# A second layer in blocks of 1024 rows, its epilogue on ScalarE and its row and head additions on GpSimd

### What does this kernel compute?

```python
h = relu(layernorm(x))
x = x + L0(h, adj)                              # first layer
h = relu(layernorm(x))
x = x + L1(h, adj)                              # second layer, the one that is changed

def L1(x, adj):                                 # x is h here
    x_norm = ln(x, g1, b1)
    mask = (adj > 0) | eye(n)
    for i in range(2):                          # heads
        h = x_norm @ ff0_w[i].T
        e = leaky_relu((h @ a_src[i])[:, None] + (h @ a_dst[i])[None, :])
        atten = softmax(where(mask, e, NEG), axis=1)
        att = ln(atten @ h + x, g2, b2)
        h_next = h_next + elu(att @ ff1_w[i].T) / 2
    return h_next
```

### Which lines change?

- The second layer takes 8 blocks of 1024 rows. A VectorE operation on weights covers 128 x 1024, and a key tile takes 48 matmuls. The 16 accumulators lie three to a bank in six banks. A mask load covers four key tiles of 1024 rows in place of eight of 512. The ring still has four buffers, now over the joint room of the first layer's two rings; within a row tile, TensorE reads the weights of neighbouring rows (every second float16, in place of every fourth).
- The row factors are computed once, transposed on TensorE, packed, stored to DRAM, and loaded by a broadcast DMA a block ahead, in place of a load, an exponential and a packing for each block.
- The epilogue: ScalarE scales the sums by tile, takes sums and sums of squares with its accumulating output, normalises, and makes the negative part of the ELU. GpSimd adds the rows of `h` for both heads in one operation, takes the power -0.5, and adds the two heads and the rows of `x`. VectorE keeps a reciprocal, two small operations and one ELU operation for each half of a block.

The diff, cut to its core (removed lines that stand in the kernel above are partly left out):

```diff
...
-LAG1 = 2
+UNR1 = 4
+TPB1 = 8
...
+    BLK1 = TPB1 * P
+    NB1 = N // BLK1
+    NQ1 = NT // UNR1
+    KT = K * TPB1
+    BANKS = (KT + 2) // 3
+    HALF = TPB1 // 2
...
+        p1 = ep_sb[:].rearrange("p (r k n) -> p r k n", r=PRING, k=K)
+        p1_half = ep_sb[:].bitcast(F16).rearrange("p (r k n h) -> p r k n h", r=PRING, k=K, h=2)
...
-        def acc1(k, t):
-            return acc[:, 2 * k + t // 2, (t % 2) * VW:(t % 2 + 1) * VW]
...
+        def acc1(i):
+            return acc[:, i // 3, (i % 3) * VW:(i % 3 + 1) * VW]
...
+            def load_mask1(b, q):
+                sp.dma_start_transpose(m_sb[:, ds(q % MBUF, 1)].rearrange("p m c n -> p (m c n)")
+                                       .rearrange("p (c n) -> p c n", n=BLK1),
+                                       mask_d[ds(b * BLK1, BLK1), ds(q * (UNR1 * P // 2), UNR1 * P // 2)])\
+                    .then_inc(mask_in, 16)
...
+            def load_weights(b):
+                pool.dma_start(w_pair[b % 2],
+                               w_d.rearrange("(o k c) n -> o k (c n)", o=1, k=K)[:, :, b * BLK1:(b + 1) * BLK1]
+                               .to_broadcast([P, K, BLK1])).then_inc(w_in[b % 2], 16)
...
+            pool.wait_ge(w_packed, 1)
+            pool.dma_start(w_d, w_words).then_inc(w_out, 16)
+            pool.wait_ge(w_out, 16)
+            load_weights(0)
+            load_weights(1)
...
+            for n in range(1, NB1 + 1):
+                if n + 1 < NB1:
+                    pool.wait_ge(p_made, S1 // 2 + n * NT)
+                    load_weights(n + 1)
+                pool.wait_ge(scaled_done, n * KT)
                 pool.wait_ge(h1_back, n * 16)
-                for k in range(K):
-                    pool.tensor_tensor(ta[:, k * TPB:(k + 1) * TPB], ta[:, k * TPB:(k + 1) * TPB], hb[:],
-                                       ALU.add).then_inc(att_done, 1)
-                pool.wait_ge(fs2_done, n * KT)
...
+                both = ta.rearrange("p (k t) d -> p k (t d)", k=K)
+                rows = hb1.rearrange("p (o t) d -> p o (t d)", o=1).to_broadcast([P, K, BLK1])
+                pool.tensor_tensor(both, both, rows, ALU.add).then_inc(att_done, 1)
+                if n < NB1:
+                    pool.wait_ge(att_done, n)
+                    load_h1(n)
+                pool.wait_ge(avar_done, n)
+                pool.tensor_tensor(arstd[:], avar[:], neg_half1[:], ALU.pow).then_inc(arstd_done, 1)
+                for i in range(2):
+                    m = 2 * (n - 1) + i + 1
+                    pool.wait_ge(elu_done, m)
+                    pool.tensor_tensor(esum, yexp[:, :, 0, :], yexp[:, :, 1, :], ALU.add).then_inc(esum_done, 1)
+                    pool.wait_ge(esum_done, m)
+                    if n > 1:
+                        pool.wait_ge(out_stored[i], (n - 1) * 16)
+                    pool.tensor_scalar(ob[i], esum, 1.0 / K, -1.0, ALU.mult, ALU.add).then_inc(mean_done, 1)
+                    pool.wait_ge(mean_done, m)
+                    pool.wait_ge(x1_back, n * 16)
+                    pool.tensor_tensor(ob[i], ob[i], xb1[:, i * HALF:(i + 1) * HALF, :], ALU.add).then_inc(ob_done, 1)
+                if n < NB1:
+                    pool.wait_ge(ob_done, 2 * n)
+                    load_x1(n)
+            for i in range(2):
+                pool.wait_ge(out_stored[i], NB1 * 16)
...
+            def sums1(n):
+                for i in range(BANKS):
+                    if i < BANKS - 1:
+                        act.wait_ge(bank_done, (n - 1) * (BANKS - 1) + i + 1)
+                    else:
+                        act.wait_ge(pv_done, S1 + n * NT)
+                    lo, hi = 3 * i, min(3 * i + 3, KT)
+                    act.copy(oc1_flat[:, lo * VW:hi * VW], acc[:, i, 0:(hi - lo) * VW]).then_inc(sums1_out, 1)
+            def att_sums(n):
+                act.wait_ge(sums1_out, n * BANKS)
+                act.wait_ge(rl1_done, n)
+                for i in range(KT):
+                    act.activation(ta[:, i, :], oc1[:, i, 0:D], ACT.Copy, scale=rl1[:, i:i + 1])\
+                        .then_inc(scaled_done, 1)
+                act.wait_ge(att_done, n)
+                for i in range(KT):
+                    act.activation(junk[:, i, :], ta[:, i, :], ACT.Copy, accum_out=asum[:, i:i + 1])\
+                        .then_inc(asum_done, 1)
+                act.wait_ge(asum_done, n * KT)
+                act.activation(amean[:], asum[:], ACT.Copy, scale=-1.0 / D).then_inc(amean_done, 1)
+                act.wait_ge(amean_done, n)
+                for i in range(KT):
+                    act.activation(junk[:, i, :], ta[:, i, :], ACT.Square, bias=amean[:, i:i + 1],
+                                   accum_out=asq[:, i:i + 1]).then_inc(asq_done, 1)
+            def att_norm(n):
+                act.wait_ge(ashift_done, n)
+                for i in range(KT):
+                    act.activation(ta[:, i, :], ta[:, i, :], ACT.Identity, bias=ashift[:, i:i + 1],
+                                   scale=arstd[:, i:i + 1]).then_inc(ln1_done, 1)
                 for k in range(K):
-                    normalised(lnT[:, k, :], aux[:, k, :], 2).then_inc(attT_done, 1)
-                act.wait_ge(ymin_done, n)
-                act.activation(yexp, ymin, ACT.Exp).then_inc(yexp_done, 1)
-                act.wait_ge(ob_done, n)
-                act.dma_start(out_t[:, ds((n - 1) * (TPB // 2), TPB // 2), :], two(ob)).then_inc(out_stored, 16)
-                wait_here(act, out_stored, n * 16)
-
-            w_block(0)
-            act.wait_ge(factors_done, 2 * K)
+                    act.wait_ge(attT_psum, (n - 1) * K + k + 1)
+                    normalised(lnT[:, k, :], aux[:, :, :].rearrange("p b n -> p (b n)"), 2).then_inc(attT_done, 1)
+            def elu_exp(n):
+                for i in range(2):
+                    m = 2 * (n - 1) + i + 1
+                    act.wait_ge(y_mm, m)
+                    act.activation(yexp.rearrange("p t k d -> p (t k d)"), aux[:, :, :].rearrange("p b n -> p (b n)"),
+                                   ACT.Relu, scale=-1.0).then_inc(yneg_done, 1)
+                    act.wait_ge(yneg_done, m)
+                    act.activation(yexp, yexp, ACT.Exp, scale=-1.0).then_inc(yexp_done, 1)
+                    act.wait_ge(ob_done, m)
+                    row = (n - 1) * BLK1 + i * HALF * P
+                    act.dma_start(out[row:row + HALF * P, :].rearrange("(t p) d -> p t d", p=P), ob[i])\
+                        .then_inc(out_stored[i], 16)
...
-            for n in range(1, NB - 1):
-                sums(n, 1)
-                w_block(n + 1)
-                ep1(n)
-            for n in (NB - 1, NB):
-                sums(n, 1)
-                ep1(n)
+            for n in range(1, NB1 + 1):
+                sums1(n)
+                att_sums(n)
+                att_norm(n)
+                elu_exp(n)
...
+            def pack_w():
+                dve.wait_ge(w_T, 1)
+                dve.tensor_scalar(w_half[:, 1], w_T_psum, WTOP, DOWN, ALU.min, ALU.mult).then_inc(w_hi, 1)
+                dve.wait_ge(w_hi, 1)
+                dve.scalar_tensor_tensor(out=w_half[:, 0], in0=w_T_psum, scalar=WTOP, in1=w_half[:, 1],
+                                         op0=ALU.min, op1=ALU.subtract).then_inc(w_packed, 1)
...
             def turn1(b, q):
-                for u in range(UNR):
-                    jt = q * UNR + u
+                for u in range(UNR1):
+                    jt = q * UNR1 + u
                     s = b * NT + jt + S1
                     if u == 0:
-                        dve.wait_ge(mask_in, (NB * NQ + b * NQ + q + 1) * 16)
+                        dve.wait_ge(mask_in, (NB * NQ + b * NQ1 + q + 1) * 16)
                     dve.wait_ge(pv_done, s - PRING + 1)
                     for k in range(K):
                         ins = dve.scalar_tensor_tensor(
-                            out=p_sb[:, u % PRING, k, :], in0=w_pair[:, k, :],
+                            out=p1[:, u, k, :], in0=w_pair[b % 2][:, k, :],
                             scalar=c_pair[:, k, ds(jt, 1)], in1=mask_at(q, u), op0=ALU.max, op1=ALU.mult)
                     ins.then_inc(p_made, 1)
...
+                dve.wait_ge(sums1_out, n * BANKS)
+                dve.reciprocal(rl1[:], oc1[:, :, D]).then_inc(rl1_done, 1)
+            def deviations1(n):
+                dve.wait_ge(asq_done, n * KT)
+                dve.tensor_scalar(avar[:], asq[:], 1.0 / D, LN_EPS, ALU.mult, ALU.add).then_inc(avar_done, 1)
+            def shifts1(n):
+                dve.wait_ge(arstd_done, n)
+                dve.tensor_tensor(ashift[:], amean[:], arstd[:], ALU.mult).then_inc(ashift_done, 1)
+            def elu_half(n, i):
+                m = 2 * (n - 1) + i + 1
+                dve.wait_ge(yexp_done, m)
+                flat = yexp.rearrange("p t k d -> p (t k d)")
+                dve.scalar_tensor_tensor(out=flat, in0=aux[:, :, :].rearrange("p b n -> p (b n)"), scalar=0.0, in1=flat,
```

(156 more changed lines are left out.)

217 lines of the change are left out of this document (59 added, 158 removed).

### What did one profiled run look like?

How to read it: one execution, slowest core, us unless ns; L and a number is a source line. 1 busy time by engine, 2 the same in 40 slices (tenths; PEclk the granted TensorE clock), 3 DMA queues, 4 the chain that set the end, 5 groups by cost and what they waited for, 6 DMA issues and landing times.

```text
span 3247.3 us, 96445 instructions
## 1 busy us (share of the span) xinstructions
PE 2952.4 (91%) x40715; PEld 2523.1 (78%) x40715; DVE 3021.4 (93%) x4100; ACT 1340.1 (41%) x1564; POOL 728.7 (22%) x611
## 2 busy tenths in 40 slices
PE   3999999999999999999589888998889988999887
PEld 3766667776666677676589888998889888998887
DVE  5899999999999999999799999999999999999997
ACT  6777777777777777777520000000000000000000
POOL 7033332223333322222001122011210112111220
PEclk9999999999999999999899999999999999999998
DMA  8777777788778777773122222222222222222220
GB/s 135 99 90 106 99 101 97 99 98 105 101 104 104 100 102 94 101 102 63 46 52 50 53 57 57 63 50 47 59 61 57 55 49 57 63 57 42 62 50 21
DMA packets 597706, 244.39 MB, mean 75 GB/s; under 512 B 545664, under 2 KB 558464, under 8 KB 597376
## 3 DMA queue, kind: packets, MB, share of 16 engines
q0 software_dynamic: 39424, 83.96, 23.5%
q1 hardware_dynamic: 538496, 138.71, 21.9%
q10 hardware_dynamic: 19456, 16.79, 2.0%
HBM read 293.87 MB, written 79.77 MB: 115 GB/s over the span
## 4 chain that ended last, share of the span: by engine, by line
DVE 49%; PE 39%; issue 4%; DMA 3%; ACT 2%; POOL 2%; SPq 0%; POOLq 0%; DVEq 0%; ACTq 0%
DVE p_sb L929 32%; PE acc L1071 13%; PE acc L1053 12%; PE acc L1039 11%; DVE p_sb L798 6%; DVE e_sb L808 6%; DMA m_sb<-mask_scratch 2%; DMA mask_scratch<-in_adj_dram 1%; DVE es L757 1%; ACT e_sb L626 1%; PE aux L1137 1%; PE aux L1120 1%; DVE v_raw L953 1%; DVE es L760 1%; DVE v L918 1%
## 5 line engine op out<-in xcount | busy, mean ns | idle before, releaser
L1071 PE MATMUL acc<-v,p_sb 128*128 128x129 f16 (+1 forms) x24576 | 1446.6, 220 | 169.9 <-DVE p_sb L929 168.2
L1071 PEld LDWEIGHTS acc<-v,p_sb 128*128 128x128 f16 x24576 | 1424.4, 114 | 190.4 <-DVE p_sb L929 179.9
L929 DVE SCALAR_TENSOR_TENSOR p_sb<-v_raw,xT_hi,m_sb 128x512 f32<-128x512 f32 x2048 | 1479.4, 797 | 21.6 <-PE acc L1071 21.0
L1053 PEld LDWEIGHTS acc<-v_raw,p_sb 128*128 128x128 f16 x12288 | 737.6, 98 | 192.9 <-issue 62.0
L1053 PE MATMUL acc<-v_raw,p_sb 128*128 128x129 f16 (+1 forms) x12288 | 794.1, 220 | 39.3 <-DVE p_sb L798 38.9
L808 DVE TENSOR_TENSOR e_sb<-e_sb,m_sb 128x1024 f32<-128x1024 f32 x512 | 672.1, 1313 | 128.1 <-ACT e_sb L626 125.7
L626 ACT ACTIVATE e_sb<-acc,beta_n,beta_s 128x1024 f32<-128x1024 f32 x512 | 617.1, 1205 | 251.6 <-PE acc L1039 223.3
L798 DVE TENSOR_TENSOR p_sb<-e_sb,p_sb 128x1024 f16<-128x1024 f32 x512 | 661.7, 1292 | 0.0
L634 ACT CAST p_sb<-e_sb 128x1024 f16<-128x1024 f32 x512 | 530.6, 1036 | 73.0 <-DVE e_sb L808 68.0
L1039 PE MATMUL acc<-xT_hi,xT_lo 128*128 128x512 f16 x1024 | 388.2, 379 | 0.0
L1039 PE MATMUL acc<-xT_lo,xT_hi 128*128 128x512 f16 x1024 | 388.1, 379 | 0.0
(11 more groups left out here) (133 smaller groups left out, 1250.3 us busy)
## 6 DMA issues: line engine op xcount, KB each, us to landing
mask_scratch<-in_adj_dram POOLq DMA_DIRECT2D x64, 1024.0 KB, 15.3
v_raw<-src_scratch ACTq DMA_DIRECT2D x16, 512.0 KB, 4.4
v<-in_x_dram SPq DMA_DIRECT2D x8, 512.0 KB, 6.3
m_sb<-mask_scratch SPq DMA_TRANSPOSE x256, 4.2
xb<-in_x_dram ACTq DMA_DIRECT2D x16, 256.0 KB, 7.6
x_scratch<-xb POOLq DMA_DIRECT2D x16, 256.0 KB, 2.7
h_scratch<-hb POOLq DMA_DIRECT2D x16, 256.0 KB, 3.5
xb<-x_scratch POOLq DMA_DIRECT2D x16, 256.0 KB, 3.4
```

The lines of the kernel that those rows point to most:

```text
L929: ins = dve.scalar_tensor_tensor(out=p_sb[:, u % PRING, k, :], in0=w_pair[:, k, :], scalar=c_pair[:, k, ds(jt, 1)], in1=mask_at(q, u), op0 ...
L1053: ins = pe.matmul(acc0(t), tile_columns(p_16[:, r, wh, s * BLK:(s + 1) * BLK], t), v0[:, ds((q * UNR + u) * (2 * VP) + vh * VP, VW)], star ...
L1071: ins = pe.matmul(acc1(k, t), p_half[:, u % PRING, k, :, 1 - wh] .rearrange("p (c n s) -> p c s n", c=TPB // 2, s=2)[:, t // 2, t % 2, :], ...
```

### How fast was the old version?

| | |
|---|---|
| time, median of 3 runs | 3249.7 us (3249.44 to 3250.44) |
| the profiled execution's own time | 3249.32 us |
| its span | 3247.3 us |
| mean granted TensorE clock | 0.991 |
| busy over the whole span: PE / DVE / ACT / POOL | 2952.4 / 3021.4 / 1340.1 / 728.7 us |
| window 2000 to 2400 us (second layer): PE / DVE / ACT / POOL busy | 362.58 / 393.35 / 18.95 / 69.05 us |
| window 1800 to 3200 us: transposes L1129 and output products L1137 on PE | 14.6 us (112) and 28.0 us (224) |
| window 1800 to 3200 us: VectorE's statistics L757 and L760, packing L905 and L909, ELU L948 and L953 | 22.8, 8.9, 10.6, 17.9, 17.1, 15.8 us |

### What was expected?

The prediction took TensorE to become the second layer's bound in place of VectorE: 150 us less there, minus 5 us at the start and 31 us in the last epilogue, net 114 us, so about 3135 us, range 3095 to 3190 us.

### Faster or slower?

The edit saved 4.7% of the run time.

The changed kernel takes 3097.82 us (median of 4 runs, 3097.31 to 3099.31), against 3249.89 us before in the same runs: a ratio of 0.9533, 95% interval 0.9516 to 0.9549, some 152 us less. The profiled execution spans 3096.1 us.

A forecast was written before the change was run, and what follows sets the result against it.

The forecast's parts named there:

- the stage: Second layer, 1640 us before: with TensorE as the bound, forecast at 1490 us, 150 us less.
- VectorE's work: Second layer: 1024 weight operations of 128x1024 at 1.15 to 1.3 us, VectorE under 1400 us in all.
- Some 20 us left for block ends: Second layer: an allowance of some 20 us for block ends within the forecast 1490 us.
- The pace: TensorE in the second layer: some 58 ns a matmul with weights ready, 1425 us for 24576 matmuls.
- The epilogue's 43 us on TensorE: Second layer: the epilogue's transposes and products take TensorE about 43 us.
- The row factors' way through DRAM: Start of the second layer: row factors go through DRAM before the first weights, costing about 5 us.
- The tail: Last epilogue, after the second layer's matmuls: twice the rows in a serial chain, about 57 us, 31 us more.
- The way to slower that was named: Epilogue steps: VectorE stands for ScalarE and GpSimd, 35 us in each of seven blocks, about 3380 us; chance of slower 0.05.

### Why the time fell, and where the prediction was off

**The main cause.** Before, VectorE set the pace of the second layer, and TensorE waited 133.3 us for it between 1800 and 3200 us. After, TensorE sets it: it waits 0.0 us between 1800 and 3000 us, and the stage is TensorE's own work, 24576 matmuls at 57.4 ns (1411 us) and some 38 us of the epilogue's transposes and products, together 1449 us; measured were 1449.6 us, in place of 1638.7. The later start takes 4 us back and the longer tail 34 us; 151 us of the span remain. Of the 189 us that the stage lost, 156 are TensorE's waiting (it was busy for 1482.4 of the 1638.7 us before). The other 33 us are busy time, 4 of them by the denser reads. For the rest there is only an estimate: before, stretches between waits were short, such as 168 matmuls in 9.86 us, 58.7 ns each, and each shows its last matmul as busy for all of its 0.22 us, not for a step of 57.4 ns; without that end these are 57.7 ns each. That share was not tried apart.

**Which part did it.** With 1024 rows and the statistics, the addition of the heads and the last addition put back on VectorE, the kernel took 3089.0 us, 8.8 us less than with all of the change. So the wide blocks, with the row factors packed once and the ELU's negative part on ScalarE, suffice to bring VectorE under TensorE's time. The reverse, the moved epilogue with 512 rows, took 3234.9 us, only 0.4% less than before, but for a wait and not for VectorE's work: GpSimd's addition of the rows of `h` took 20.8 us a block beside VectorE's weight operations, and VectorE stood 8.2 us for it. With one small VectorE operation a block behind which that addition starts, it took 2.7 us, and the kernel 3120.2 us. So either part brings most of the gain, the moved epilogue only with that break, and the two do not add, since TensorE's 1450 us end it.

**VectorE's work was sized rightly.** The prediction gave a 128x1024 weight operation 1.15 to 1.3 us and VectorE under 1400 us in all. The operations were busy for 1312.5 us, 1.28 us each, and in all VectorE was busy for 1343 us of the stage. With one of TensorE's three products left out and the break for GpSimd, VectorE ran without a pause and the stage took 1322 us (one run).

**The stage was sized too long, by 40 us.** This is the step that missed: 1490 us were forecast, 1449.6 measured, and with it 3135 us in place of 3097.8. Three terms were too large. "Some 20 us left for block ends" had no row behind it and is zero: 2304 matmuls run across a block's end in 132.34 us, 57.4 ns each. The pace was taken as some 58 ns from a stretch of only 192 matmuls, 11.27 us with the end of the last one: 14 us too much over 24576 matmuls. The epilogue's 43 us on TensorE, added up from busy times, are 38, as the end of each group overlaps the next matmuls: eight transposes show 1.04 us and hold the matmuls up for 0.88, sixteen products 2.00 and 1.84. The mechanism was right and these sizes were not; the measured time lies in the range, 3 us above its low end.

**The costs came out nearly as sized, the tail in part by luck.** The row factors' way through DRAM was put at 5 us before the first weights; VectorE's first weight operation started 3.0 us later than before, and TensorE's first matmul 4.2 us later. The tail, the last block's epilogue, was put at 57 us and took 59.6, but its terms were off both ways: ScalarE's 64 operations took 22.1 us in place of 19, the power, transposes and products some 13 in place of 10, and the two halves of the ELU and the additions 14 in place of 18. In the trace after, its parts (start, length) include:

```profile
3037.50 4.79 ACT v_raw L757 x16
3042.29 0.08 issue
3042.37 4.49 POOL v_raw L566
3046.86 0.02 issue
3046.89 4.79 ACT v_raw L761 x32
...
3051.95 6.27 ACT v_raw L767 x32
...
3058.49 2.92 POOL arstd L571
```

With the statistics and additions on VectorE the tail is 51.4 us: VectorE's statistics take 4.5 us there in place of ScalarE's two passes of 11.3 us.

**The way to slower that was named exists, but not here.** It was that VectorE stands in each block until ScalarE and GpSimd have delivered. In the changed kernel that wait does not occur. With 512 rows it was 8.20 us a block, and with 1024 rows and one of TensorE's three products left out 15.77 us, both through GpSimd's addition, which made no headway beside VectorE's weight operations. What keeps it away in the changed kernel is that TensorE is the slower engine: VectorE pauses for it before about every second key tile (252 of 512, 0.31 us on average), and in such a pause the addition gets in. The cost then falls on VectorE, in one weight operation of 5.23 us (the others take about 1.28), and the ring of four weight buffers hides it from TensorE. VectorE's timeline after, and GpSimd's:

```profile
1955.00 5.23 DVE L979 SCALAR_TENSOR_TENSOR ep_sb<-v_raw,xT_hi,m_sb 128x1024 f32<-128x1024 f32 x1 [0.27 <-PE acc L1107]
```

```profile
1954.22 4.93 POOL L566 TENSOR_TENSOR v_raw<-v_raw,xT_hi 128x2048 f32<-128x2048 f32 x1 [15.01 <-ACT v_raw L757]
```

**TensorE did not become faster by the denser reads.** With only the step of the reads put back to every fourth float16, the kernel took 3102.2 us, 0.14% more; a single load went from 97 to 113 ns, but the loads run beside the matmuls (both engines' rows are busy for all of 400 us at once), and those went from 57.4 to 57.6 ns.

### What carries over to other kernels?

Where one engine feeds another in a ring, take the pace of the fed engine from a long stretch in which everything is ready, so that the end of its last operation does not count, and let the stage end there: two ways of unloading the feeder do not add beyond that bound, and the second one may only lengthen the tail. Before work is moved to GpSimd beside a dense stream of VectorE operations on two memory operands, look at what its operation waits for. Try to start it right behind a short operation of VectorE that is not part of the stream, and check its duration against the one that it has when VectorE is still.

### What did the runs show of the hardware that was not expected?

- A GpSimd addition that starts in the middle of VectorE's gapless weight operations does not take turns with them, it waits for their end: 20.78 us in place of 2.33 (128x1024) and 28.04 in place of 4.48 (128x2048), each ending about one undisturbed duration after VectorE's last operation. Started 0.15 us after a short reciprocal, the addition over 128x1024 took 2.69 us: the first weight operation behind the reciprocal was under way by then and took 0.70 us, and the second, of 2.85 us, stood for it. The Trainium skill, "SBUF — State Buffer", sections "SBUF: two separate sides" and "Who interferes with whom", states that a VectorE instruction with two SBUF inputs contends with a GpSimd instruction that reads SBUF, and that whichever starts first keeps the shared port pair for its whole instruction while the other fully blocks. The trace agrees where the addition got in ahead of a weight operation: in the changed kernel that one took 5.23 us in place of 1.28. Where VectorE was at it, the wait was longer than the instruction in hand, with 512 rows some 28 operations of 0.66 us. That this pair of ports is the reason was not tried apart; the runs show the order and the durations. Nor do they show why an addition that starts right behind another VectorE operation gets in between weight operations: the one behind the reciprocal, and GpSimd's later additions behind VectorE's ELU operation (2.25 us in place of 1.26).
- A weight load that takes every fourth float16 shows 113 ns in place of 97 for every second, and the matmuls' pace changes only from 57.4 to 57.6 ns.
- After TensorE had stood for 6.81 us with 512 rows and the moved epilogue, its granted clock was 0.50, the lower level, from 2026 to 2030 us, and the next 384 matmuls took some 63 ns each (61 a block later), in place of 57.4: the wait cost 1 to 2 us a block beyond its own length.
